# First attention's value products spread over four heads, with two feed-forward weights made three-valued later and the values' weights split later

## The chip, the cores and the metric

The kernel runs on all 8 NeuronCores of one Trainium2 chip. Two cores share one of the 4 batch elements; every weight goes to all cores, and no core waits for another. The metric is the device time in microseconds (us) of the slowest core, and the figure for a kernel is the median of its runs. Five engines work on a core: TensorE (PE in the rows, with its weight loads as PEld), VectorE (DVE), ScalarE (ACT), GpSimd (POOL) and SyncE (SP), which here only issues transfers.

## The reference, cut to what matters

```python
h = concat(patch_tokens, text_tokens)                       # 709 tokens x 256 per batch element
h = h + L0_attn(layernorm(h))   # 32 query heads of 16 dims, 8 key/value groups, causal, two softmaxes per output head
h = h + L0_ffn(layernorm(h))    # gate, up, down: three-valued weights, rounded activations
h = h + L1_attn(layernorm(h))   # 16 heads of 64, softmax over the queries
h = h + L1_ffn(layernorm(h))    # w1, w2: three-valued weights

def _weight_quant(w):                                       # "three-valued"
    scale = 1.0 / clip(mean(abs(w)), 1e-05)
    return clip(round(w * scale), -1.0, 1.0) / scale

# _L0_attn_ref
qkv = x @ Wqkv
scores = einsum('bhqd,bhkd->bhqk', q, k) / sqrt(HD);  aw = softmax(where(causal, scores, -inf))
attn = einsum('bhqk,bhkd->bhqd', aw[:, :, 0] - lam * aw[:, :, 1], v) * (1.0 - LAMBDA_INIT)
y = transpose(attn @ Wproj).reshape(...);  return y @ Wproj
```

## The kernel before

The program is a row of stages, each an nc.Block in which every engine has its own written order; at the end of a stage all engines meet. The stages are `stage_embed` (tokens), `stage_qkv`, `stage_heads` (first attention), `stage_proj`, the first feed-forward (`stage_ffn`, second=False), `stage_attn1`, and the second feed-forward. Semaphores order the work within a stage.

`stage_embed` loads six weights, all but the first by `load_ffn_weights` (L306); ScalarE sums their absolute values (`sizes`, L458), W1's last.

`stage_qkv` projects six tiles of 128 tokens in `TILE_ORDER` (2, 0, 1, 3, 4, 5). Beside that it makes five weights (GATE, UP, W1, DOWN, W2) three-valued: ScalarE's `round_up` (L915), VectorE's two clips (L900, L902), sixteen or so transposes of TensorE after tiles 1 to 5 (`jobs_after`, L848; `turn_weights`, L969), and two evacuations, one by ScalarE (L922) and one by VectorE (L905). SyncE writes each projected tile to DRAM in three transfers (L858 to L860) and, behind the tiles 0 and 1, loads the first two of eight groups back in another layout (`load_group`, L195: four query heads, keys, values). GpSimd splits group 0 into bfloat16 parts (`split`, L211: four operations on queries and keys together, L221 to L227, then eight copies, L230 to L237).

`stage_heads` has 8 groups of QH = 4 heads, so 32 heads; n numbers the head, g the group, r = n mod 4. For each head TensorE makes scores A (query by key, L1285) in five tiles through three banks, from which VectorE takes each row's maximum (L1170, L1175), two heads ahead. `negate` (L1180) splits the negated maxima into two bfloat16 parts (L1186, L1189, VectorE), TensorE turns them (`turn_m`, L1263), ScalarE copies them (L1103), and TensorE makes scores B (key by query, L1296) with the maximum already subtracted, in five tiles through two banks; ScalarE takes the exponential (L1123) and writes e. `turn_q` (L1258, L1099) turns the query three heads ahead. When the four heads of a group have e, GpSimd clears what lies above the diagonal (`cut`, L1065), and TensorE multiplies e by the values (`pv`, L1300) in ten pieces; a piece has eight matmuls, for four heads at 32 columns of the array each. The order of TensorE is written out in `period` (L1332): a step u does A tile u, B tile u - 1, at u = 2 `turn_q`, at u = 3 `turn_m`, and then a piece of `pv` if `PIECES_AT` and `PV_STEP` (L795, L796) say so. Before, they place no piece at r = 0, four at r = 1 (512, 384, 256 and 128 columns), three at r = 2 (197 each) and three at r = 3 (197, 197, 69). After the steps stand `turn_k` at r = 0 and `turn_o` at r = 1 (four transposes) and r = 2 (two), which turn the output of the group before; these share a bank with `turn_m`, and so wait for ScalarE's copy of it.

SyncE loads the rest of the groups in this stage, and then all that the second attention needs (`load_attn1`, L124), Wv and Wc included.

`stage_proj` turns the heads' output, multiplies by Wproj, writes it to DRAM, reads it back in the other layout (L1425, L1435), and turns and multiplies six tiles again. GpSimd splits weights of the second attention (`weight_parts`, `value_upper`, `value_rest`). `stage_ffn` ends with VectorE's `last_hidden` (L1700), TensorE's down product, and the statistics of the next norm.

## Time and profile before

| | us |
|---|---|
| median of 3 runs | 491.03 (486.95 to 499.24) |
| the profiled execution, slowest core's time | 490.21 |
| its span, first to last instruction (core 2) | 488.5 |
| spans of the 8 cores | 482.3 to 488.5 |
| PE, DVE, ACT, POOL busy | 398.4, 345.6, 302.6, 182.6 |

Times in the rows are counted from the span's start. By the timeline the stages begin at about: qkv 43.5, heads 75.1, proj 250.4, first feed-forward 274.0, second attention 319.1, second feed-forward 452.6. A row of the timeline has start, duration, engine, line, operation, tiles, the count of merged instructions, and in brackets how long the engine had been idle and what released it.

### The profile page before, as it was taken

What the parts mean: (1) busy time and instruction counts of PE and PEld (TensorE: products, weight loads), DVE (VectorE), ACT (ScalarE), POOL (GpSimd) and SP (SyncE); (2) the same over time, 40 slices, a digit from 0 to 9 for tenths busy, and PEclk for the clock granted to TensorE, in tenths of its full rate; (3) what the DMA queues carried; (4) which work ended last, traced back from release to release, by engine and by line L of the source; (5) the groups of instructions that cost most, each with busy time, mean ns of one, the idle gap of its engine ahead of it and who ended that gap; (6) DMA issues with size and microseconds to landing.
All of it is one profiled execution on the core that took longest, in us unless ns stands there. A gap on an engine that the chain in (4) does not pass through costs nothing. (4 is left out here: it accounts for less than half of the span.)

```text
span 488.5 us, 9370 instructions; the slowest of 8 cores (482.3 to 488.5 us)
## 1 busy us (share of the span) xinstructions
PE 398.4 (82%) x3244; PEld 254.2 (52%) x3247; DVE 345.6 (71%) x1154; ACT 302.6 (62%) x588; POOL 182.6 (37%) x323
## 2 busy tenths in 40 slices
PE   0897976889899898898976567578999999998235
PEld 0485653545454454554444324377777777765014
DVE  3778885898898988978433785667666666663793
ACT  1376761998887887877601666636565665564474
POOL 7100067644837548303451035143454543311100
PEclk9955995799999999999987777989999999999655
DMA  8990356668910000000003000010000000000000
GB/s 185 311 219 4 77 115 99 66 72 177 211 12 1 3 3 2 0 1 3 1 1 119 1 1 0 1 54 1 3 1 0 2 2 1 0 2 1 1 1 32
DMA packets 65969, 21.84 MB, mean 45 GB/s; under 512 B 53939, under 2 KB 63562, under 8 KB 65922
## 3 DMA queue, kind: packets, MB, share of 16 engines
q1 hardware_dynamic: 64650, 19.77, 19.5%
q10 hardware_dynamic: 1272, 1.48, 1.3%
q8 instruction: 26, 0.43, 0.4%
q14 instruction: 21, 0.17, 0.1%
HBM read 17.76 MB, written 3.48 MB: 43 GB/s over the span
## 5 line engine op out<-in xcount | busy, mean ns | idle before, releaser
L1123 ACT ACTIVATE heads_e<-heads_psB 128x512 f32<-128x512 f32 (+3 forms) x160 | 85.8, 560 | 24.6 <-PE heads_psB L1296 22.9
L2173 ACT ACTIVATE attn_e<-attn_masked_scores,attn_negm 128x709 f32<-128x709 f32 (+5 forms) x96 | 58.6, 613 | 44.6 <-DVE attn_negm L2216 44.4
L2216 DVE CUSTOM_DVE_ANT_0 attn_masked_scores<-attn_psS,raw_stack 128x709 f32<-128x709 f32 (+5 forms) x96 | 49.4, 560 | 20.1 <-PE attn_psS L2314 10.1
L1296 PE MATMUL heads_psB<-heads_qT,heads_kT 98*128 98x197 bf16 (+2 forms) x320 | 56.9, 268 | 8.0 <-ACT heads_e L1123 7.9
L1175 DVE CUSTOM_DVE_ANT_0 heads_masked<-heads_psA,raw_mask 128x454 bf16<-128x454 f32 (+3 forms) x128 | 50.7, 423 | 13.9 <-PE heads_psA L1285 13.7
L1285 PE MATMUL heads_psA<-heads_kT,heads_qT 96*128 96x454 bf16 (+6 forms) x256 | 56.6, 305 | 1.5 <-ACT heads_qT L1099 1.0
L1315 PE MATMUL heads_psO<-heads_e,heads_v 128*32 128x197 f32 (+5 forms) x640 | 49.9, 370 | 0.4 <-POOL heads_e L1069 0.4
L1170 DVE TENSOR_REDUCE heads_mpart<-heads_psA 128x1 f32<-128x512 f32 x64 | 41.4, 651 | 3.2 <-PE heads_psA L1285 3.1
L1069 POOL TENSOR_SCALAR_AFFINE_SELECT heads_e<-heads_e 128x512 f32<-128x512 f32 (+5 forms) x54 | 28.2, 562 | 37.3 <-ACT heads_e L1123 37.3
L1296 PEld LDWEIGHTS heads_psB<-heads_qT,heads_kT 98*128 98x128 bf16 x320 | 26.7, 99 | 26.9 <-ACT heads_qT L1103 10.5
L1285 PEld LDWEIGHTS heads_psA<-heads_kT,heads_qT 96*128 96x128 bf16 (+1 forms) x256 | 20.0, 103 | 29.7 <-DVE heads_mpart L1170 14.1
L1099 ACT ACTIVATE heads_qT<-heads_psM 96x768 bf16<-96x768 bf16 x32 | 25.6, 801 | 9.5 <-PE heads_psM L1260 9.5
L1949 POOL TENSOR_TENSOR attn_q_rest<-raw_raw,attn_q_upper 128x710 fp32r<-128x710 f32 x7 | 11.8, 1692 | 37.8 <-DVE attn_q_upper L1944 37.8
L1103 ACT ACTIVATE heads_qT<-heads_psM 2x710 bf16<-2x710 bf16 x32 | 24.2, 756 | 2.8 <-PE heads_psM L1267 1.9
L1175 DVE CUSTOM_DVE_ANT_0 heads_masked<-heads_psA,raw_mask,heads_mpart 128x128 bf16<-128x128 f32 x64 | 24.3, 380 | 0.0
L1315 PEld LDWEIGHTS heads_psO<-heads_e,heads_v 128*32 128x32 f32 x640 | 16.9, 108 | 12.0 <-issue 9.3
L2314 PE MATMUL attn_psS<-raw_raw 64*128 64x454 f32 (+3 forms) x128 | 20.5, 414 | 1.9 <-DVE attn_negm L2216 1.9
L1055 POOL TENSOR_TENSOR all_att<-heads_w 128x128 f32<-128x128 f32 (+1 forms) x16 | 6.2, 389 | 41.6 <-DVE heads_w L1212 41.6
L2378 PE MATMUL attn_psO<-attn_e,raw_rest 128*64 128x355 f32 (+5 forms) x168 | 18.9, 344 | 0.0
L2173 ACT ACTIVATION_READ_ACCUMULATOR attn_e<-attn_masked_scores,attn_negm 128x1 f32 (+1 forms) x96 | 18.1, 188 | 0.0
L1260 PE MATMUL heads_psM<-all_ident,raw_stack 128*96 128x128 bf16 x192 | 17.3, 230 | 0.9 <-DVE heads_kT L1199 0.9
L1766 ACT ACTIVATE ffn_sg<-ffn_psG,ffn_tk 128x512 f32<-128x512 f32 x18 | 11.9, 683 | 8.7 <-PE ffn_psU L1880 7.9
(400 smaller groups left out, 992.4 us busy)
## 6 DMA issues: line engine op xcount, KB each, us to landing
front_w<-in_L_ffn_w SPq DMA_DIRECT2D x2, 1024.0 KB, 16.4
q_scratch<-qkv_o SPq DMA_DIRECT2D x6, 256.0 KB, 2.1
raw_raw<-q_scratch SPq DMA_DIRECT2D x32, 48.0 KB, 3.2
front_w<-in_L_ffn_w_gate SPq DMA_DIRECT2D x1, 1024.0 KB, 12.0
front_w<-in_L_ffn_w_up SPq DMA_DIRECT2D x1, 1024.0 KB, 15.9
front_w<-in_L_ffn_w_down SPq DMA_DIRECT2D x1, 1024.0 KB, 16.2
all_wc<-in_L_attn_Wc SPq DMA_DIRECT2D x1, 1024.0 KB, 13.8
all_wq<-in_L_attn_Wq SPq DMA_DIRECT2D x2, 512.0 KB, 16.0
```

Of the source, the lines that this page charges most:

```text
L1069: pool.affine_select(out=block, in_=block, compare_op=ALU.is_ge, fill=0.0, base=0, pattern=[[0, r1 - r0], [1, min(P, cols)]], channel_mult ...
L1099: act.activation(qT[0:96, r, :], psQ[0:96, 0:TP], ACT.Copy).then_inc(s_qT, 1)
L1103: act.activation(qT[96:98, r, 0:T + 1], psMb[96:98, 0:T + 1], ACT.Copy).then_inc(s_mT, 1)
L1123: act.activation(e[:, s, r, B_AT[u]:B_AT[u] + B_COLS[u]], psB[:, (r + u) % 2, 0:B_COLS[u]], ACT.Exp, scale=HD ** -0.5).then_inc(s_exp, 1)
L1170: last = dve.tensor_reduce(far, scores, AX.X, ALU.max, negate=True)
L1175: last = dve.tensor_tensor_reduce(masked[0:rows, M_AT[i]:M_AT[i] + cols], scores, mask[0:rows, end - cols:end], -1.0, far if k0 else 3e38, ...
L1285: last = pe.matmul(psA[0:rows, bank, at:at + cols], qT[0:96, r, Q_AT[i]:Q_AT[i] + rows], kT[0:96, s, k0:k0 + cols], start=True, stop=True)
L1296: last = pe.matmul(psB[:, (r + u) % 2, at:at + cols], kT[:, s, j * P:(j + 1) * P], qT[:, r, q0:q0 + cols], start=True, stop=True)
L1315: last = pe.matmul(psO[32 * r:32 * r + 32, bank, c0:c0 + cols], v[:, s, j, :], e[:, s, r, at:at + cols], start=(j == 0), stop=final)
L2173: act.activation(e[0:rows, s, hh, E_AT[j]:E_AT[j] + w], masked[0:rows, u % 4, 0:w], ACT.Exp, bias=negm[0:rows, s, u:u + 1], scale=-1.0, ac ...
L2216: dve.tensor_tensor_reduce(masked[0:rows, u % 4, 0:w], psS[0:rows, b0:b0 + w], mask[0:rows, K_AT[j]:K_AT[j] + w], -1.0, 3e38, ALU.add, ALU ...
L2314: last = pe.matmul(psS[0:rows, at[hh]:at[hh] + 2 * Q_OWN[j]], kk[dims[hh], s, keys], q[dims[hh], s, :].rearrange("p (two n) -> p two n", t ...
```

## The change

It has five parts.

1. `stage_embed` and `stage_qkv` no longer load, sum or convert W1 and W2; three weights are left, whose six jobs follow the tiles 1 to 3.
2. Keys and values go to DRAM in one transfer per tile. Group 0 is loaded behind the second tile stored, group 1 behind the fourth (with only three landings awaited); their values are loaded in `stage_heads`. Group 0's split is halved: VectorE does the four first operations behind tile 3, GpSimd the eight copies.
3. In `stage_heads` the far pieces of `pv` come first, three at r = 0 (steps 3, 4, 5), three at r = 1 (steps 1, 2, 3), then one near piece at r = 2 (512 columns, step 2) and three at r = 3 (384, 256, 128, steps 1, 2, 3); group 7 keeps the old order of pieces. `negate` moves from VectorE to GpSimd, which runs it between the cuts and the halves of each split. VectorE copies each half of the output in another head. `turn_o` has two transposes at r = 1 and four at r = 2.
4. Behind the loads for the second attention SyncE loads W1 and W2 where Wv and Wc were; ScalarE sums them behind its last exponential, one small matmul and three small VectorE operations follow at the end, and `stage_proj` makes them three-valued: two `round_up`, four clips, 32 transposes in four jobs (two before the first z tile, one after the third and the fifth), four evacuations by ScalarE. z tiles use three banks instead of four.
5. Wv and Wc are loaded in the first feed-forward, and GpSimd splits the first parts of Wv at its end.

```diff
-        self.ks = dram("k_scratch", [TP, 128])
-        self.vs = dram("v_scratch", [TP, 128])
+        self.kvs = dram("kv_scratch", [2, TP, 128])
...
+SPLIT_BEHIND = 3
+
+LOAD_BEHIND = {0: 1, 1: 3}
+STORED_BEFORE = {0: 2, 1: 3}
...
-                sizes(W1)
...
-PIECES_AT = [0, 0, 4, 7, 10]
-PV_STEP = 1
+PIECES_AT = [0, 3, 6, 7, 10]
+PV_STEP = (3, 1, 2, 1)
...
-        order = [GATE, UP, W1, DOWN, W2]
-        SUMMED = [GATE, UP, DOWN, W1]
...
+        order = SUMMED = [GATE, UP, DOWN]
+        jobs = wide_jobs(GATE, k.gateT) + wide_jobs(UP, k.upT) + tall_jobs(DOWN, k.downT)
+        jobs_after = lambda t: [n for n in (2 * t - 2, 2 * t - 1) if 0 <= n < len(jobs)]
...
                     for g in range(GROUPS):
-                        if tiles_read(g) == t + 1:
-                            heads.load_group(sp, g)
+                        if LOAD_BEHIND.get(g) == i:
+                            sp.wait_ge(s_stored[0], 32 * STORED_BEFORE[g])
+                            heads.load_scores(sp, g)
...
-                heads.split(pool, 0, heads.s_step)
+                heads.split(pool, 0, heads.s_step, 1)
...
+                    if i == SPLIT_BEHIND:
+                        dve.wait_ge(heads.s_init, 2)
+                        heads.split(dve, 0, heads.s_step, 0)
...
+                def negate(n):
+
+
+                    s = n % 2
+                    if n >= 4 * NG:
+                        return
+                    pool.wait_ge(s_max, AU * n + AU)
+                    if n >= 2:
+                        pool.wait_ge(s_M, n - 1)
+                    pool.tensor_copy(mS[:, s, :, 0], negm[:, s, :]).then_inc(s_mh, 1)
+                    pool.wait_ge(s_mh, n + 1)
+                    pool.tensor_tensor(mS[:, s, :, 1], negm[:, s, :], mS[:, s, :, 0], ALU.subtract).then_inc(s_mS, 1)
...
+                    negate(4 * g + 2)
+                    if g + 2 < NG:
+                        pool.wait_ge(s_Q, 4 * g + 4)
+                        front.split(pool, g + 2, front.s_step, 0)
+                    negate(4 * g + 3)
+                    if g + 2 < NG:
+                        front.split(pool, g + 2, front.s_step, 1)
+                    negate(4 * g + 4)
...
+                for n, unread in enumerate((k.w1T, k.w2T)):
+                    act.wait_ge(k.s_late[n], 16)
+                    act.activation(unread[:, :, :].rearrange("p a b -> p (a b)"), k.late[n], ACT.Abs, accum_out=k.late_sum[:, n:n + 1]).then_inc(s_lsum, 1)
...
-                            if has_pv and 0 <= u - PV_STEP < PIECES_AT[r + 1] - PIECES_AT[r]:
-                                pv(g - 1, 1 - s, PIECES_AT[r] + u - PV_STEP)
+                            if has_pv and 0 <= u - PV_STEP[r] < PIECES_AT[r + 1] - PIECES_AT[r]:
+                                pv(g - 1, 1 - s, PIECES_AT[r] + u - PV_STEP[r])
...
+                round_up(0)
                 for c in range(DC):
                     act.wait_ge(s_Y, 2 * c + 2)
                     act.activation(yT[:, c, 512:T], psY[:, 2 * c + 1, 0:T - 512], ACT.Copy).then_inc(s_yT[c], 1)
+                round_up(1)
+                for n in range(2):
+                    act.wait_ge(s_lt, n + 1)
+                    act.activation(jobs[n][2], psW[n], ACT.Copy).then_inc(s_lev, 1)
...
+                    if t + 1 in LATE_BEHIND:
+                        n = 2 + LATE_BEHIND.index(t + 1)
+                        pe.wait_ge(s_lev, n)
+                        turn_late(n)
...
+                if not second:
+
+                    pool.wait_ge(k.s_values, 16 * (DC + 1))
+                    for n in range(2):
+                        k.value_upper(pool, n, s_wvu)
+                        k.value_rest(pool, n, s_wvu, n + 1, s_wvr)
```

## Rows read from the trace of the kernel before

**Rows 1.** The page's TensorE clock in 40 slices of 12.2 us, in tenths.
```profile
PEclk9955995799999999999987777989999999999655
```

**Rows 2.** Windows without and with value products: length, busy time of each engine, clock, transfers.
```profile
92.00:108.60 16.60, 13.01 (x127) 8.12 (x125) 15.51 (x68) 15.68 (x29) 8.36 (x17) 1.00 0.62 67
158.00:175.00 17.00, 15.69 (x176) 8.51 (x173) 15.11 (x63) 13.82 (x25) 10.73 (x18) 1.00 0.01 3
```

**Rows 3.** Timeline of the end of embed and of qkv, until the heads begin.
```profile
42.36 0.48 DVE L625 SCALAR_TENSOR_TENSOR all_h_res<-embed_ps_im,embed_dqh,embed_pos 99x256 f32<-99x256 f32 x1
43.05 0.19 ACT L461 ACTIVATION_READ_ACCUMULATOR front_tern<-front_w 128x1 f32 x1
...
62.10 1.05 PE L975 MATMUL qkv_ps_w<-all_ident,front_tern 128*128 128x128 bf16 x16
...
64.98 0.99 POOL L221 TENSOR_TENSOR raw_stack<-raw_raw,raw_zero 128x480 bf16<-128x480 f32 x1 [20.40 <-DMA raw_raw<-v_scratch]
...
67.22 1.85 POOL L225 TENSOR_TENSOR raw_stack<-raw_rest,raw_zero 128x480 bf16<-128x480 f32 x1
...
68.46 1.03 PE L963 MATMUL qkv_ps_kv<-front_wqkv,qkv_xT 128*128 128x256 f32 x4
...
71.17 0.83 POOL L230 TENSOR_TENSOR raw_stack<-raw_stack,raw_zero 128x384 bf16<-128x384 bf16 x1
...
73.94 0.26 POOL L237 CAST raw_stack<-raw_rest 128x96 bf16<-128x96 f32 x1
...
74.34 0.45 SPq L860 DMA_DIRECT2D v_scratch<-qkv_o  x1
...
75.23 0.85 PE L1255 MATMUL heads_psM<-all_ident,raw_stack 128*98 128x128 bf16 x6 [3.73 <-PEq L850]
```

**Rows 4.** Timeline: the first B tile of head 0, of heads 20, 21, 22 and 24.
```profile
86.54 0.61 PE L1296 MATMUL heads_psB<-heads_qT,heads_kT 98*128 98x512 bf16 x1
...
184.02 0.38 PE L1296 MATMUL heads_psB<-heads_qT,heads_kT 98*128 98x512 bf16 x1 [0.48 <-ACT heads_e L1123]
...
188.35 0.38 PE L1296 MATMUL heads_psB<-heads_qT,heads_kT 98*128 98x512 bf16 x1
...
194.52 0.38 PE L1296 MATMUL heads_psB<-heads_qT,heads_kT 98*128 98x512 bf16 x1
...
204.09 0.38 PE L1296 MATMUL heads_psB<-heads_qT,heads_kT 98*128 98x512 bf16 x1 [0.48 <-ACT heads_e L1123]
```

**Rows 5.** Timeline: an exponential and a far piece at r = 3, a near piece at r = 1.
```profile
180.66 0.60 ACT L1123 ACTIVATE heads_e<-heads_psB 128x512 f32<-128x512 f32 x1 [0.39 <-PE heads_psB L1296]
...
180.89 0.54 PE L1315 MATMUL heads_psO<-heads_e,heads_v 128*32 128x197 f32 x8
...
188.66 1.06 PE L1315 MATMUL heads_psO<-heads_e,heads_v 128*32 128x512 f32 x8
```

**Rows 6.** Groups by line: shapes, count, busy time, mean ns of one, idle before.
```profile
L918 ACT ACTIVATE front_w<-front_w,front_magic,front_scale 128x2048 f32<-128x2048 f32 x5 | 10.4, 2087 | 0.0
...
L900 DVE TENSOR_SCALAR front_w<-front_w 128x2048 f32<-128x2048 f32 x5 | 6.8, 1354 | 0.0
...
L1949 POOL TENSOR_TENSOR all_wv_rest<-all_wv,all_wv_upper 128x512 fp32r<-128x512 f32 x3 | 3.8, 1278 | 0.2
```

**Rows 7.** One line's durations in ns, min/median/max, with first and last start.
```profile
L1186 DVE CAST heads_mS<-heads_negm x32: 159/168/1024, 83.6 to 234.8; 128x6 bf16<-128x6 f32 x32
```

**Rows 8.** Timeline: the end of heads, and proj's return from DRAM and end.
```profile
248.81 0.32 POOL L1055 TENSOR_TENSOR all_att<-heads_w 128x64 f32<-128x64 f32 x1 [1.08 <-DVE heads_w L1212]
...
262.20 1.09 PE L1513 MATMUL proj_psT<-all_identf,proj_z 128*128 128x128 f32 x4 [3.65 <-DMA proj_z<-y_scratch]
...
273.50 0.30 ACT L1489 ACTIVATE all_token_sd<-all_token_stats,all_epsc 128x6 f32<-128x6 f32 x1 [1.30 <-DVE all_token_stats L1476]
```

**Rows 9.** Timeline: the end of the first feed-forward.
```profile
308.42 1.89 POOL L1855 TENSOR_TENSOR ffn_hq<-ffn_hr,ffn_uc 128x1024 bf16<-128x1024 f32 x1 [4.96 <-ACT ffn_hr L1781]
...
313.56 0.43 DVE L1707 TENSOR_SCALAR ffn_hq<-ffn_hr 128x512 bf16<-128x512 f32 x1 [0.17 <-ACT ffn_hr L1781]
```

More of the change, by code:

```diff
@@ L185, in __init__ @@
         self.s_lam = k.sem(ctx, "lam_loaded")
-        self.s_stored = k.sem(ctx, "projections_stored")
+        self.s_stored = [k.sem(ctx, f"projections_stored{n}") for n in range(2)]
         self.stack = k.sb(ctx, "stack", [P, 2, NT, 5, ST], BF16)
@@ L209, in constants, with split @@
         pool.wait_ge(self.s_init, 2)
-    def split(self, eng, g, step):
+    def split(self, eng, g, step, half=None):
         s, n = g % 2, 4 * g
-        eng.wait_ge(self.s_raw[g], 96)
+        eng.wait_ge(self.s_raw[g], 80 if g in LOAD_BEHIND else 96)
         zeros = lambda n: self.zero[:, :].unsqueeze(2).unsqueeze(3).to_broadcast([P, NT, n, HD])
@@ L265, in __init__ @@
         self.heads = heads
-        self.s_w = [k.sem(ctx, f"w_loaded{i}") for i in range(6)]
+        self.s_w = [k.sem(ctx, f"w_loaded{i}") for i in range(W1)]
         self.s_wqkv = k.sem(ctx, "wqkv_loaded")
@@ L810, in causal_mask, with wide_jobs, tall_jobs @@
                        pattern=[[-1, P]], channel_multiplier=1).then_inc(s, 1)
+def wide_jobs(i, dst):
+    return [(i, [(c, kc, c * P) for c in range(FC)], dst[:, kc, :]) for kc in range(DC)]
+def tall_jobs(i, dst):
+    return [(i, [(c, 4 * half + kc, kc * D + c * P) for kc in range(4) for c in range(DC)],
+             dst[:, 4 * half:4 * half + 4, :].rearrange("p a c -> p (a c)")) for half in range(2)]
 def stage_qkv(k, front):
@@ L1216, in _ @@
                 maxima(0, 0, lambda u: None)
-                maxima(1, 1, lambda u: negate(0, 0, u))
+                maxima(1, 1, lambda u: None)
                 def period(g):
@@ L1268, in turn_m, with turn_o @@
                     last.then_inc(s_M, 1)
-                def turn_o(g, half):
-                    c0, c1 = ((0, 4), (4, 6))[half]
+                def turn_o(g, n):
+                    c0, c1 = ((0, 4), (4, 6))[halves_of(g)[n]]
                     for c in range(c0, c1):
-                        last = pe.transpose(turned(g, half)[:, (c - c0) * P:(c - c0 + 1) * P], oT[:, c * P:(c + 1) * P], k.identf[:, :])
+                        last = pe.transpose(turned(g, n)[:, (c - c0) * P:(c - c0 + 1) * P], oT[:, c * P:(c + 1) * P], k.identf[:, :])
                     last.then_inc(s_oturn, 1)
@@ L1300, in pv @@
                 def pv(g, s, piece):
-                    j, q0, cols, at = PIECES[piece]
+                    pieces, diagonal = pieces_of(g), diagonal_of(g)
+                    j, q0, cols, at = pieces[piece]
                     if piece == 0:
@@ L1378, in _ @@
                 pe.wait_ge(s_on, 2 * (NG - 3) + 2)
-                for half in range(2):
-                    pe.wait_ge(s_oT, 2 * (NG - 2) + half + 1)
-                    turn_o(NG - 2, half)
+                for n in range(2):
+                    pe.wait_ge(s_oT, 2 * (NG - 2) + n + 1)
+                    turn_o(NG - 2, n)
                 for piece in range(len(PIECES)):
@@ L1388, in _ @@
                 turn_o(NG - 1, 1)
+                pe.wait_ge(s_lsum, 2)
+                pe.matmul(psB[:, 0, 0:2], k.onesf[:, :], k.late_sum[:, :], start=True, stop=True).then_inc(s_ltot, 1)
 Y_PIECES = ((0, 512), (512, T))
 Z_EARLY = P * T // D // P
+Z_BANK = [t % 3 for t in range(TILES)]
+LATE_BEHIND = (3, 5)
 def stage_proj(k):
@@ L1441, in _ @@
                     k.weight_parts(pool, m, s_upper, 2 * m, s_rest)
-                for n in range(2):
-                    k.value_upper(pool, n, s_upper)
-                    k.value_rest(pool, n, s_upper, 5 + n, s_rest)
             @block.vector
@@ L1522, in project @@
                     last.then_inc(s_mm, 1)
+                for n in range(2):
+                    turn_late(n)
                 turn(0)
```

247 lines of the change are left out of this document (143 added, 104 removed).

## The prediction

> **What bounds the kernel now.** The views were read in this order: the spans of the cores, which are close together, so that one core can stand for all; the timeline at the stages' ends, because every engine waits there and a stage costs what its last engine takes; then windows and the timeline inside the heads, the longest stage that the change touches; last the groups by line for prices. The chain of waits on the page reaches back only through the last stage, and the change leaves that stage alone.
>
> At the end of qkv the reader sees who is last. TensorE's last projection ends at 69.5, GpSimd's split at 74.2, SyncE's last issue at 74.8, and TensorE's first transpose of the heads comes at 75.2 [rows 3]. So SyncE's queue ends this stage, with GpSimd 0.6 before it.
>
> In the heads, without value products, ScalarE is busy 15.68 of 16.60 us and TensorE 13.01; with them TensorE is busy 15.69 of 17.00 and ScalarE 13.82 [rows 2]. A group (here heads 20 to 23, r = 0 to 3) takes 204.09 - 184.02 = 20.07 us: 4.33 at r = 0, 6.17 at r = 1, and 9.57 for r = 2 and 3 together, 4.8 each [rows 4]. TensorE's own work in it is 15.69 / 17.00 x 20.07 = 18.5. The bound thus changes within a group: ScalarE (15.68 / 16.60 x 4.15, with the way over TensorE and back: about 4.2 a head) where there is no value product, TensorE where four pieces stand together. At r = 3 it is neither: an exponential waited 0.39 because a value piece stood ahead of its B tile [rows 5].
>
> In proj TensorE waits 3.65 us for the return from DRAM [rows 8], and the clock is in part granted at its lower level, 1.2 instead of 2.4 GHz, in the slices from 73 to 98 and from 244 to 305 [rows 1].
>
> **The change part by part.** Times are of the profiled execution: span 488.5, 490.2 with what lies around it, 0.8 below the median.
>
> Embed: the sum of W1 goes. It was ScalarE's last work, ending at 43.24; VectorE ended at 42.84 [rows 3]. Gain 0.4, not the 1.9 of the whole operation, as VectorE is next.
>
> Qkv: gone are two `round_up` of 2.09, four clips of 1.35 [rows 6], 32 transposes (2.1 by the row of sixteen [rows 3]) and four evacuations. TensorE made its last sixteen transposes but for a tail of 2 us after the last tile; one batch stood ahead of it. Its last product then ends at 69.5 less most of 1.05: 68.6. ScalarE and VectorE copy the tile (0.7, estimate from 256 columns in 0.48), and SyncE issues two transfers of 0.45: 70.2. SyncE's queue must not be behind by then: from its old end, 74.8, go six issues of 0.45 (keys and values together), two value loads of about the same, and, since group 1 waits for a store that is long issued, one landing of up to 1.8: 74.8 - 2.7 - 0.9 = 71.2, with the landing 69.4. I take 70.2, between them and where TensorE puts it. GpSimd: group 0 is loaded earlier by a store and the values, some 1.1 before the 64.98 of the row; VectorE does its four operations at 0.7 (estimate from the same 0.48), 63.9 to 66.7, and GpSimd its eight copies in 74.20 - 71.17 = 3.0 [rows 3], to 69.7. VectorE then is 2.8 us late for nothing: its next copy is the fifth tile's, whose product ends at 66. So SyncE stays last and the heads begin at 70.6 instead of 75.2: 4.6 gained. Bounds: 3.6 (71.2 and 0.4 for the meeting) and 5.5 (68.6, and half of what follows).
>
> The way into the heads, from 75.2 to the first B tile at 86.5 [rows 3, 4], keeps its 11.3, less 0.3 for `negate` leaving VectorE between two heads' maxima (bounds 0 and twice the 0.17 and 0.17 of its pair). Group 1's first half now is on GpSimd ahead of head 0's `negate`: four operations of about 1.1 from 72.0, to 76.5, where the first B tile comes at 81.6 and needs `negate` some 2.5 before. Covered by about 2.5; beyond, every us would delay all heads.
>
> Heads: TensorE's sum of work does not change; 18.5 is the floor, which would give 1.55 a group, 11 us over the seven groups with value products. What it gives depends on where pieces stand. Prices [rows 5]: 512 columns 1.06, 197 columns 0.54, of which 0.48 counts where pieces overlap the next tile; by the line between them 384 0.8, 256 0.6, 128 0.4, 69 0.25 (estimates). `turn_k` took 0.85 at the lower clock [rows 3], so 0.45 at the higher; I take the same for four output transposes and half for two. Old r = 1 was TensorE's alone: 6.17 less pieces of 2.7 less 0.45 leaves 3.0 a head for its own steps.
> - r = 0: 3.0 + 3 x 0.48 + 0.45 = 4.9, less up to 0.3, as the end of one head and the tiles of the next interleave without waits: 4.7 (before 4.33). The pieces stand at steps 3 to 5, behind the B tiles that ScalarE needs first, so TensorE's sum decides.
> - r = 1: pieces 197, 197, 69 from step 1, then two transposes that wait for ScalarE's copy of the maxima: the picture of old r = 2 and 3, so 4.8 (before 6.17).
> - r = 2: 512 columns at step 2 make the third exponential start 0.5 late; then the copy, four transposes, two A tiles: 4.95.
> - r = 3: 384 columns at step 1, where old r = 3 had 197, delay the second exponential 0.3 more, and nothing there catches up: 4.8 + 0.3 = 5.1.
> The sum is 19.55 against 20.07: 0.5 a group, though group 1 (which turned no output) gains less: 6.5 x 0.5 = 3.2 in all. Bounds: 11 (the floor), and -3 (0.4 lost a group, if `turn_o`'s wait at r = 2 adds to the 512). I take 3.2, nearer to the measured r = 2 and 3 than to the floor.
>
> `negate` on GpSimd: GpSimd is busy 10.73 of 17.00 [rows 2], so 12.7 a group; four pairs of small operations at about 0.5 add 2, 14.7 of 19.5. What is queued behind each is a cut or half a split; TensorE's `turn_m` waits for it. The tightest is that of head 4g + 3 behind the first half (4.4 us), itself behind the cut (3.4, estimate: six clears at 0.57): ready about 9 us into the group, wanted at 4.7 + 4.8 + 2.5 = 12.0. Hidden. For VectorE it takes away 32 casts whose time runs from 0.16 to 1.02 us [rows 7]; VectorE was off the path there, so nothing is gained.
> The Trainium skill ("SBUF — State Buffer", section "SBUF: two separate sides") says that VectorE and GpSimd share a port pair as an exclusive lock, the loser blocked for the whole instruction. The 1.02 beside a median of 0.17 for six columns agrees with it [rows 7].
>
> The heads' end: group 7's near and far order stays. ScalarE's two sums (about 4 us) lie beside the last products. One small matmul and three small VectorE operations (0.5) follow the last output; GpSimd's last addition, 0.32 [rows 8], covers part: 0.3 lost, bounds 0 and 0.8.
>
> Proj: ScalarE gets 2 x 2.09 and four evacuations of 1024 columns at half of that, VectorE 4 x 1.35, TensorE 4 x 0.53 (half of 1.05) [rows 3, 6]. `round_up(0)` and the first clip lie under the Y products, `round_up(1)`, clips and two jobs under the return from DRAM, in which TensorE idles 3.65 before 262.2 [rows 8]; ScalarE, with 2.09 and two evacuations in it, overruns it by about 0.2. The two other jobs stand between the last tiles: TensorE 2 x 0.53, and ScalarE's evacuation of 1.0 comes ahead of tile 4 and ahead of the table load and the root that end the stage. Together 1.7 lost; bounds 0.5 (only TensorE's half hidden) and 3.5 (both evacuations and a table load of over 1 fully on the path). GpSimd's two value parts that leave were hidden.
>
> First feed-forward: 2 MB of transfers lie under 45 us of work. GpSimd's last rounding ends at 310.3, and its four operations (two at 1.28 [rows 6], two at half: 3.8) end at 314.1, before the next stage's 319.1; but VectorE's two halves of `last_hidden`, on the path at 313.0 and 313.6 [rows 9], now stand beside them. In qkv a GpSimd operation beside VectorE's clips took 1.85 instead of 0.99 [rows 3]. I take 0.3 lost, bounds 0 and 0.8.
> By the Trainium skill's lock (same section) the first of the two could be blocked for a whole GpSimd operation of 1.28 us, which would make the loss 1.3 and the sum 1.0 higher.
>
> Sum: -0.4 - 4.6 - 0.3 - 3.2 + 0.3 + 1.7 + 0.3 = -6.2. 490.2 - 6.2 = 484.0.
>
> **Rivals.** B, TensorE reaches its floor in the heads. For it: pieces are spread evenly, and the idle 0.39 shows stalls that a better place removes. Against: 384 columns still stand ahead of the second B tile. Heads -11 instead of -3.2: 490.2 - 14.0 = 476.2, so 476.
> C, the clock. TensorE was idle 3.65 us before 262.2 and 3.7 before 75.2, and the granted clock fell to its lower level around each. New work (two jobs) fills part of the first gap, and the second shrinks to 2 us. If the clock stays up, what TensorE does in the 6 us behind 262.2 takes half (3 gained), and of the 11 us into the heads some 2 go: 484.0 - 3 = 481, or 479 with both.
> D, slower: GpSimd becomes the pacer. Place: `negate` of head 4g + 3 behind the split. If GpSimd's operations are stretched beside VectorE as 0.99 to 1.85, the half takes 8.2 instead of 4.4, and this with the cut ends at 12.5 against 12.0 wanted; it decides from there, and then each of the six groups with a split loses 1 to 3 us: 484.0 + 12 = 496. Against: in the heads that same operation took 0.99 again and again.
> E, the spread does nothing: `turn_o` and the large pieces give back at r = 0, 2 and 3 all that r = 1 gains (0 instead of -3.2), and proj loses its upper bound: 484.0 + 3.2 + 1.8 = 489.
>
> **How the numbers follow.** Forecast 0.50 (its own range 481 to 488), B 0.14, C 0.16, D 0.06, E 0.14. The time is 484.0. The range 477 to 490 takes in most of B's side, C and E. About 2% (9.8 us) is what a measurement of this kernel tells from no change, so faster means below 481.2: B, 0.09 of C and 0.05 of the forecast: 0.28. Slower means above 500.9: the tail of D, 0.03. The rest, 0.69, is within 2%.
>
> **What would show it.** In the changed profile: the heads' first transpose at 70 to 71, SyncE's issue last before it; B tiles of a group 4.7, 4.8, 4.95, 5.1 apart; GpSimd's `negate` ready 2 us before `turn_m`; ScalarE's evacuations ahead of the last z tiles, proj 25 us long; `last_hidden` at most 0.3 longer. It is wrong if a group takes under 19 or over 20.3 us, if a wait on GpSimd's `mS` appears before `turn_m`, or if the clock row changes at 256 to 270.

## The result: 0.8% shorter, where 1.3% was forecast

The changed kernel takes 0.9923 of the time of the one before (95% interval 0.9903 to 0.9943), which is 3.8 us on 491.03; the median of its 22 runs is 486.09 us. The forecast, 484.0 on 490.2, is a ratio of 0.9874. So the direction was right, the change is real and under 2%, and 2 to 3 us of the expected 6.2 are missing. Two later measurements of the same kernel gave 0.9917 and 0.995.
Where they are missing is read best from the mean of the eight cores, since the cores of one run differ by 6 to 12 us. Stage lengths here run from TensorE's first matmul in a stage to its first in the next. "Before" is the mean of two traces (the kernel before, and the experiment e6_table_before, which touches only heads 0 to 3; rows on the heads are from the first alone), "changed" of three traces of the changed kernel.

| us, mean over 8 cores | before | changed | difference | forecast |
|---|---|---|---|---|
| start of qkv | 42.41 | 41.71 | -0.7 | -0.4 |
| qkv | 30.90 | 27.30 | -3.6 | -4.6 |
| first transpose to first B tile | 11.31 | 10.66 | -0.65 | -0.3 |
| heads 0 to 3 | 17.78 | 19.12 | **+1.3** | 0 |
| head 4 to the end of the heads | 146.16 | 143.52 | -2.6 | -2.9 |
| proj | 26.1 | 27.6 | +1.5 | +1.7 |
| first feed-forward | 41.1 | 42.1 | **+1.0** | +0.3 |
| second attention | 138.3 | 138.8 | +0.5 | 0 |
| second feed-forward | 30.3 | 30.15 | -0.2 | 0 |
| sum | | | -3.45 | -6.2 |

The cores of one trace differ in some of these stages by the granted clock: proj took 24.5 to 28.0 us before and 23.8 to 29.2 after, the first feed-forward 39.0 to 43.3 and 39.7 to 42.7. Between the end of head 3 and the end of the heads they agree within 0.3, so only there are tenths of a microsecond safe.

**The profile after**, of its slowest core, 5 (span 485.4 us). First the page's TensorE clock, as in [rows 1]:

```profile
PEclk9965995799999999999987888979999999999656
```

Three slices from 267 us on read 8 instead of 7; the stages there also begin some 5 us earlier than before.

The end of qkv, as in [rows 3] (timeline):

```profile
67.50 1.03 PE L1006 MATMUL qkv_ps_kv<-front_wqkv,qkv_xT 128*128 128x256 f32 x4
...
70.95 0.26 POOL L269 CAST raw_stack<-raw_rest 128x96 bf16<-128x96 f32 x1
...
71.13 0.45 SPq L911 DMA_DIRECT2D kv_scratch<-qkv_o  x1
...
72.34 0.51 PE L1326 MATMUL heads_psM<-all_ident,raw_stack 128*98 128x128 bf16 x6 [3.81 <-PEq L902]
```

SyncE is still the last engine, 0.4 behind GpSimd, and TensorE again waits 3.8 us. The second group's loads, whose wait reaches back to a landing, stand ahead of the stores of the last two tiles. On the eight cores of this trace that wait of TensorE is 2.3 to 3.9 us.

A steady stretch of the heads with value products, as the second of [rows 2] (length, busy PE, PEld, DVE, ACT, POOL, clock, transfers), and the B tiles that open heads 20 to 24, as in [rows 4]:

```profile
147.00:164.00 17.00, 15.98 (x185) 9.10 (x184) 14.60 (x62) 14.46 (x25) 10.57 (x26) 1.00 0.01 2
```
```profile
180.39 0.38 PE L1367 MATMUL heads_psB<-heads_qT,heads_kT 98*128 98x512 bf16 x1 [0.38 <-ACT heads_e L1188]
185.09 0.38 PE L1367 MATMUL heads_psB<-heads_qT,heads_kT 98*128 98x512 bf16 x1
189.88 0.38 PE L1367 MATMUL heads_psB<-heads_qT,heads_kT 98*128 98x512 bf16 x1
194.85 0.38 PE L1367 MATMUL heads_psB<-heads_qT,heads_kT 98*128 98x512 bf16 x1
200.03 0.38 PE L1367 MATMUL heads_psB<-heads_qT,heads_kT 98*128 98x512 bf16 x1 [0.38 <-ACT heads_e L1188]
```

TensorE is busy 15.98 of 17.00 us, where it was 15.69. The four heads take 4.70, 4.79, 4.97 and 5.18, 19.64 together; forecast were 4.7, 4.8, 4.95 and 5.1.

The opening of head 0, first in the kernel before, then in the changed one (timelines of ScalarE and TensorE):

```profile
85.73 0.76 ACT L1103 ACTIVATE heads_qT<-heads_psM 2x710 bf16<-2x710 bf16 x1 [1.93 <-PE heads_psM L1267]
86.50 1.28 ACT L1123 ACT_TABLE_LOAD   x1
87.80 1.08 ACT L1123 ACTIVATE heads_e<-heads_psB 128x512 f32<-128x512 f32 x2
```
```profile
82.20 0.76 ACT L1169 ACTIVATE heads_qT<-heads_psM 2x710 bf16<-2x710 bf16 x1 [1.73 <-PE heads_psM L1338]
...
83.01 0.61 PE L1367 MATMUL heads_psB<-heads_qT,heads_kT 98*128 98x512 bf16 x1
...
83.72 1.28 ACT L1188 ACT_TABLE_LOAD   x1 [0.76 <-PE heads_psB L1367]
...
85.01 1.08 ACT L1188 ACTIVATE heads_e<-heads_psB 128x512 f32<-128x512 f32 x2
```

Before, ScalarE loads the table of the exponential at once behind its copy of the maxima, beside the first B tile (86.54 in [rows 4]), and the exponential starts 1.26 behind that tile. After, the load waits for the tile, and the exponential starts 2.00 behind it. Nothing in the prediction touches this.

The end of the first feed-forward, as in [rows 9]:

```profile
307.44 1.51 ACT L1905 ACTIVATE ffn_hr<-ffn_hm,ffn_uc,ffn_col 128x512 f32<-128x512 f32 x2
...
308.27 1.29 POOL L2079 TENSOR_TENSOR all_wv_rest<-all_wv,all_wv_upper 128x512 fp32r<-128x512 f32 x1
308.37 1.80 DVE L1831 TENSOR_SCALAR ffn_hq<-ffn_hr 128x512 bf16<-128x512 f32 x2 [2.70 <-ACT ffn_hr L1905]
309.99 0.38 PE L2025 MATMUL ffn_psH<-all_ident,ffn_hq 128*128 128x128 bf16 x4 [2.63 <-DVE ffn_hq L1831]
```

Two operations that took 0.43 each before (the second is in [rows 9]) now fill 1.80: the first, due at 308.37, lasts 1.47 and ends 0.28 behind GpSimd's operation, and the second takes 0.41. TensorE's wait ahead of its transposes is 2.63 on seven of the eight cores, where it was 1.59 or 0.76.

The end of proj, as the last row of [rows 8] (ScalarE's last copy of a late weight, the table of the root, and the root):

```profile
267.98 1.02 ACT L1593 ACTIVATE all_w2T<-proj_psT 128x1024 bf16<-128x1024 bf16 x1 [1.27 <-PE proj_psT L1618]
269.02 1.28 ACT L1595 ACT_TABLE_LOAD   x1
270.31 0.30 ACT L1595 ACTIVATE all_token_sd<-all_token_stats,all_epsc 128x6 f32<-128x6 f32 x1
```

VectorE's last statistics end at 269.99. Before, ScalarE waited 1.30 for them and the root began 0.04 behind them; now it begins 0.32 behind, when the table load is done.

### The profile page after: what moved, and what is told of

It reads as the page before. It is cut to its first block and busy times, and to the rows that moved or that the text cites. A ratio compares the mean times of both kernels' runs of the same rounds, so it can differ in the third digit from the quotient of the medians.

```text
span 485.4 us, 9408 instructions; the slowest of 8 cores (478.0 to 485.4 us)
## 1 busy us (share of the span) xinstructions
PE 397.4 (82%) x3247; PEld 253.9 (52%) x3247; DVE 335.6 (69%) x1091; ACT 305.0 (63%) x592; POOL 187.8 (39%) x384
## 5 line engine op out<-in xcount | busy, mean ns | idle before, releaser
L1188 ACT ACTIVATE heads_e<-heads_psB 128x512 f32<-128x512 f32 (+3 forms) x160 | 84.3, 559 | 24.2 <-PE heads_psB L1367 22.4
L1244 DVE TENSOR_REDUCE heads_mpart<-heads_psA 128x1 f32<-128x512 f32 x64 | 39.2, 651 | 4.3 <-PE heads_psA L1356 4.0
L1112 POOL CAST heads_mS<-heads_negm 128x6 bf16<-128x6 f32 x32 | 6.4, 199 | 55.6 <-DVE heads_negm L1249 55.6
```

Source lines behind the costliest of these rows:

```text
L1188: act.activation(e[:, s, r, B_AT[u]:B_AT[u] + B_COLS[u]], psB[:, (r + u) % 2, 0:B_COLS[u]], ACT.Exp, scale=HD ** -0.5).then_inc(s_exp, 1)
L1244: last = dve.tensor_reduce(far, scores, AX.X, ALU.max, negate=True)
```

## Two theories, and what they expect

Theory A: the missing time went into waits that the change made at the edges: the table load in head 0, a block of VectorE by GpSimd at the end of the first feed-forward, and the granted clock behind both. Theory B: the moved work itself is late, the negated maxima on GpSimd behind a split, the transfers of Wv and Wc in the feed-forward, and the steps of the heads give back what the spread gains.

## Experiments

**e1_table.** The two waits go back to where the kernel before had its one.

```diff
+                for stored in front.s_stored:
+                    act.wait_ge(stored, 32 * FIRST_STORES)
                 for n in range(3):
                     q_out(n, n)
                 m_out(0, 0)
...
-                for stored in front.s_stored:
-                    act.wait_ge(stored, 32 * FIRST_STORES)
                 for g in range(NG):
                     period(g)
```

> The changed kernel with one edit: ScalarE's two waits for the stored projections stand ahead of its first copy in the heads again, not between its fourth copy and the first exponential. Theory A (the table load of the exponential took over the wait for the first B tile): the table load starts within 0.1 us of the end of the copy of the maxima, the first exponential 1.3 us behind the first B tile instead of 2.0, and head 0 takes about 0.7 less on every core (5.85 becomes 5.15 where the clock is back early, 6.55 becomes 5.85 where it isn't); the rest of the program is as long as before. Theory B (head 0 is long because GpSimd makes the negated maxima behind a split): head 0 keeps 5.85 to 6.55.

Timeline, core 4:

```profile
80.10 1.28 ACT L1190 ACT_TABLE_LOAD   x1
...
80.14 0.61 PE L1366 MATMUL heads_psB<-heads_qT,heads_kT 98*128 98x512 bf16 x1
...
81.40 1.08 ACT L1190 ACTIVATE heads_e<-heads_psB 128x512 f32<-128x512 f32 x2
```

The load starts before the tile, the exponential 1.26 behind it. Head 0 takes 5.17 (mean over the cores) instead of 6.35, and heads 0 to 3 17.58 instead of 19.15. Theory A holds, with twice its size. The load itself is 0.74 of the 1.57; the rest goes with the granted clock. It comes back 1.9 to 5.0 us behind the first B tile of head 0 in e1. In the changed kernel that was 2.2 to 2.3 us on the two cores where head 0 took 5.85, and 6.9 us and more on five of the others. Head 1 takes 4.14 on all cores, where it took 4.14 to 4.93.

**e6_table_before**, the counterpart: the kernel before with that wait moved behind the fourth copy.

> The kernel before with one edit: ScalarE's wait for the stored projections stands behind its fourth copy, between it and the first exponential, where the changed kernel has it. Theory A (the table load takes over the wait for the first B tile): the table load starts 0.7 behind the first B tile instead of at its start, head 0 takes 0.7 to 1.4 more than its 5.1 to 5.5, and heads 0 to 3 together 18.5 to 19.3 instead of 17.8. Theory B (a wait for a transfer that has long landed costs nothing): 17.8.

Timeline, core 0:

```profile
84.49 0.75 ACT L1103 ACTIVATE heads_qT<-heads_psM 2x710 bf16<-2x710 bf16 x1 [1.80 <-PE heads_psM L1267]
85.99 1.28 ACT L1123 ACT_TABLE_LOAD   x1 [0.74 <-PE heads_psB L1296]
```

Head 0 takes 6.48 instead of 5.20, heads 0 to 3 take 19.49 instead of 17.78. That is more than the 18.5 to 19.3 expected, and the load starts 0.69 behind the first B tile on all eight cores. The place of the wait alone makes the whole loss, in either kernel, and one wait does it (the changed kernel has two).

**e3_negate and e4_places** each undo one part of the heads, **e11_undone** both (cuts; in e3 both operations of `negate` are VectorE's again, with their waits).

```diff
-                    pool.tensor_copy(mS[:, s, :, 0], negm[:, s, :]).then_inc(s_mh, 1)
+                        dve.tensor_copy(mS[:, s, :, 0], negm[:, s, :]).then_inc(s_mh, 1)
```
```diff
-PIECES_AT = [0, 3, 6, 7, 10]
-PV_STEP = (3, 1, 2, 1)
+PIECES_AT = [0, 0, 4, 7, 10]
+PV_STEP = (1, 1, 1, 1)
```

> The changed kernel with the old places of the value pieces alone (none at r = 0, four at r = 1, three at r = 2 and at r = 3, all from step 1), far pieces still first. Theory A (the spread is what makes a group shorter): a group takes 20.0 to 20.4 instead of 19.64 (r = 0 about 4.3, r = 1 about 5.7 with four far pieces and the turn of the output, r = 2 about 5.1, r = 3 about 5.1), some 3 us over the stage. Theory B (the group is shorter because the cast of the maxima left VectorE): a group keeps 19.6 to 19.7.

> The changed kernel with the negated maxima split by VectorE again, as before; all else as changed. It tells what shortens a group with value products from 20.06 to 19.64 us. The last run has shown that the new places of the pieces alone carry 0.14 of it (19.78 without them). Theory A (the order, far pieces first with the turns of the output as two and four, carries the rest, 0.28): a group keeps 19.6 to 19.7. Theory B (the cast and the subtraction that left VectorE carry it): a group takes 19.9. On head 0: with the table load as the cause of its length it keeps 5.85 to 6.55; were it GpSimd's late maxima, it would take 5.1 to 5.2. The way from the first transpose to the first B tile gets at most 0.3 longer.

> The changed kernel with the old places of the value pieces and with the negated maxima on VectorE, so both parts undone. Singly they lengthened a group by 0.14 and 0.20 and group 1 by 0 and 0.68. If they act on the same wait (VectorE frees the banks of the scores too late at r = 2), a group takes 19.8 to 19.9; if they add up, 20.0, the 20.06 of the kernel before; what is left to 20.06 belongs to the order of the pieces and the turns of the output.

| us | heads 4 to 7 | a steady group | its r = 0, 1, 2, 3 | last four heads and end |
|---|---|---|---|---|
| before | 19.53 | 20.06 | 4.32, 6.18, 4.80, 4.77 | 26.31 |
| e11: new order alone | 19.45 | 19.78 | 4.32, 5.19, 5.09, 5.18 | 25.71 |
| e4: order, maxima on GpSimd | 19.33 | 19.78 | 4.32, 5.14, 5.15, 5.18 | 25.71 |
| e3: order, new places | 20.03 | 19.84 | 4.70, 4.80, 5.17, 5.17 | 25.98 |
| changed: all three | 19.35 | 19.64 | 4.70, 4.79, 4.97, 5.17 | 25.98 |

From head 4 to the stage's end this is 146.16, 144.07, 143.94, 145.20 and 143.52. So what stays changed in e11 brings 2.1 of the 2.6: far pieces first, two turns of the output at r = 1 instead of four, VectorE's copies of the output in other heads. These three are called the order here; no run takes them apart. The new places alone lose 1.1 on top of it, the maxima on GpSimd alone gain 0.1, and only both together gain 0.55. The expectations missed this: e4's 19.78 and e3's 19.84 each lie between the two theories, e11's 19.78 just under its lowest figure, and group 1 lost 0.68 in e3. Theory B falls for head 0, which keeps 6.50 in e3.

Why the places need `negate` on GpSimd is seen in e3, core 2, in head 5 and again in head 22 (timelines; TensorE's last row is `turn_q`):

```profile
104.87 1.09 POOL L253 TENSOR_TENSOR raw_rest<-raw_raw,raw_stack 128x480 f32<-128x480 f32 x1
105.08 0.90 DVE L1205 TENSOR_TENSOR heads_lt<-heads_lt 128x1 f32<-128x1 f32 x1
...
107.10 1.09 POOL L257 TENSOR_TENSOR raw_rest<-raw_rest,raw_stack 128x480 f32<-128x480 f32 x1
...
107.69 0.53 DVE L1243 TENSOR_TENSOR heads_mS<-heads_negm,heads_mS 128x6 bf16<-128x6 f32 x1
...
108.27 0.31 PE L1331 MATMUL heads_psM<-all_ident,heads_mS 70*2 70x70 bf16 x3 [0.48 <-DVE heads_mS L1243]
...
189.25 0.51 POOL L264 COPY raw_stack<-raw_stack 128x384 bf16<-128x384 bf16 x1
...
189.34 0.43 DVE L1263 TENSOR_TENSOR heads_rc<-heads_rc,heads_coef 128x8 f32<-128x8 f32 x1
...
189.80 0.29 DVE L1267 TENSOR_TENSOR heads_w<-heads_psM,heads_rc 128x128 f32<-128x128 f32 x1
...
190.15 0.54 PE L1324 MATMUL heads_psM<-all_ident,raw_stack 128*96 128x128 bf16 x6
```

and the same operation of head 22 in the changed kernel:

```profile
189.92 0.17 DVE L1272 TENSOR_TENSOR heads_rc<-heads_rc,heads_coef 128x8 f32<-128x8 f32 x1
...
190.12 0.29 DVE L1276 TENSOR_TENSOR heads_w<-heads_psM,heads_rc 128x128 f32<-128x128 f32 x1
...
190.52 0.50 PE L1331 MATMUL heads_psM<-all_ident,raw_stack 128*96 128x128 bf16 x6
```

An operation on one element takes 0.90 beside GpSimd's 1.09, and one on eight takes 0.43 beside a copy of 0.51 instead of 0.17; `turn_q` comes 0.84 behind the head's first B tile instead of 0.64. The groups give a check of their own: in e3, r = 2 takes 5.22 in groups 2 to 5, in which GpSimd splits a later group, and 4.97, as in the changed kernel, in group 6, where nothing is left to split. So it is not VectorE's own work that costs there, but its meeting with the split. On GpSimd, `negate` waits for VectorE's maxima (0.68 us of idle time at 111.29, core 5) and holds the second half of the split back for as long; that this is why the two meet less is argued from the order and not tested.

**e2_gap** moves the four operations on the values' weights to an idle time, **e5_lock_before** makes the kernel before do as the changed one does.

```diff
+                    if not second and t == TL - 1:
+                        pool.wait_ge(k.s_values, 16 * (DC + 1))
+                        for n in range(2):
+                            k.value_upper(pool, n, s_wvu)
+                            k.value_rest(pool, n, s_wvu, n + 1, s_wvr)
                     if not second and 1 <= t < TL:
                         n = t - 1
```

> The changed kernel with one edit: GpSimd's four operations on the values' weights stand ahead of its last rounding of a hidden row in the first feed-forward (where it had 4.96 us of idle time), not behind it. Theory A (the operation of 1.29 us on GpSimd blocked VectorE's first half of the last hidden row, and the longer idle time of TensorE then cost clock in the next stage): the two halves on VectorE take 0.43 each again, the first feed-forward is 1.0 shorter (42.65 becomes 41.6 on most cores), the granted clock at the start of the second attention falls for 3.4 us instead of 6.8, and that stage takes 138.2 instead of 139.1; 1.9 in all. Theory B (the loads of Wv and Wc in that stage cost the time): nothing changes, since they are where they were. A loss by operations of VectorE in the new place stays below 0.5.

> The kernel before with one edit: GpSimd's first two pairs of value parts leave proj and stand at the end of the first feed-forward, behind its last rounding; all loads stay where they were. Theory A (contention of GpSimd and VectorE there): the first feed-forward is 1.0 longer, VectorE's first half of the last hidden row takes about 1.4 instead of 0.43, and the second attention takes 139.1 instead of 138.2. Theory B (the loads of Wv and Wc, which here stay in the heads, are the cause): both stages keep their length.

In e2 both halves take 0.43, and the stage 41.90 on nearly every core. In the changed kernel it took 42.65 on six cores and 41.0 on two; the mean gains 0.3. The cores with 41.90 have the lower clock in the same three stretches of the stage as the six with 42.65, so like is compared with like there: 0.75. The second attention takes 138.1 on three cores and 139.1 on five. In e5 the halves take 1.37 together on core 1, TensorE's wait for them grows from 0.76 to 1.37, and the stage from 39.37 to 39.70; the second attention keeps 138.2. So the block is real in both kernels, adds 0.6 or 1.0 to TensorE's wait, and costs 0.3 to 0.75 by the moment at which the two engines meet, not the 1.0 expected. The rest of the +1.0 in the first table goes with the clock: without the block, the cores of the kernel before take 39.4 where it falls twice in the stage and 41.9 or 43.3 where it falls three times. The part of theory A that put the second attention's loss on it falls: there is none in e5. Theory B's transfers fall too: in e2 they are where they were.

**e8_warm** asks whether the clock follows TensorE's idle times. **e9_both** has the edits of e1 and e2 and no extra matmuls; **e10_best** and **e14_longer** add some to it. The edit of e10:

```diff
+                for _ in range(4):
+                    pe.matmul(psT[:, 2, :], k.ident[:, :], k.gateT[:, 0, 0:512], start=True, stop=True)
                 for n in range(2):
                     turn_late(n)
+                for _ in range(4):
+                    pe.matmul(psT[:, 0, :], k.ident[:, :], k.gateT[:, 0, 0:512], start=True, stop=True)
                 turn(0)
...
+                if not second:
+                    pe.wait_ge(s_sg, 2 * TL)
+                    pe.wait_ge(s_hm, 2 * TL)
+                    for _ in range(12):
+                        pe.matmul(psG[:, 0, :], k.ident[:, :], k.gateT[:, 0, 0:512], start=True, stop=True)
```

In e14 the second four are nine. e8 has the same three places and four more, without the edits of e1 and e2.

> The changed kernel with extra matmuls of 512 columns on TensorE, whose results nobody reads, in seven of its idle times: 9 at the end of qkv, 7 at the end of the heads, 4 and 4 in proj around the first two late jobs, 8 at its end, 6 at the start and 12 at the end of the first feed-forward. Theory A (the granted clock falls because of these idle times): the clock stays at its higher level over more of 245 to 320 and of 70 to 90 us, proj takes 24.5 to 26 instead of 27.9, the first feed-forward 39 to 41 instead of 42.2, the second attention 138.2 on all cores, and the whole is 3 to 8 us shorter than the changed kernel: 478 to 483. Theory B (the clock doesn't follow these idle times, or the extra work only comes in the way): each stage is as long as before or up to 1 us longer, and the whole 486 to 489.

> The changed kernel with both edits: ScalarE's two waits ahead of its first copy in the heads, and GpSimd's four operations on the values' weights ahead of its last rounding in the first feed-forward. By the single runs, heads 0 to 3 take 17.6 instead of 19.15 and the first feed-forward is 0.75 shorter on the cores where it took 42.65: 2.3 in all, so 483.8 where the changed kernel has 486.1. If the two losses are only moved to a later wait, it stays at 486.

> The changed kernel with the two edits of the run before (ScalarE's waits early, GpSimd's value parts in an idle time) and the extra matmuls kept where they paid: 4 and 4 in proj around the first two late jobs, 12 at the end of the first feed-forward. By the single runs: heads 0 to 3 in 17.6, proj 2 to 3 shorter than 27.9, the second attention 137.2 where it was 139.1, so 480 to 482 where the changed kernel has 486, and a ratio of 0.975 to 0.985 to the kernel before. If the clock in these stages is set by something else, proj and the second attention stay as they are and the ratio is 0.987 to 0.992.

> As the kernel with both edits and the extra matmuls in proj and at the end of the first feed-forward, with 9 instead of 4 matmuls between the second late job and the first z tile, where TensorE still idled 1.4 to 2.5 us. If proj's clock follows that idle time, proj is 1 to 2 us shorter than the 27.05 it had with 4, and the ratio to the kernel before 0.980 to 0.985. If the granted clock there is set by the work of the stage before, it stays at 26.5 to 27.5 and 0.985 to 0.989.

| us, mean over the cores | ratio to before (interval) | proj | proj and first feed-forward | second attention |
|---|---|---|---|---|
| changed | 0.9923 (0.9903 to 0.9943) | 27.95 | 70.2 | 138.99 |
| changed, e12 and e16 | 0.9917 and 0.995 | 27.89, 27.00 | 70.1, 68.8 | 138.83, 138.61 |
| e8_warm, six of the cores | 0.9864 (0.9797 to 0.9932) | 22.4 | 68.0 | 137.24 |
| e9_both | 0.9912 (0.9878 to 0.9947) | 28.88 | 70.8 | 138.73 |
| e10_best | 0.9869 (0.9818 to 0.992) | 27.05 | 69.4 | 137.25 on all cores |
| e14_longer | 0.9800 (0.9684 to 0.9915) | 26.14 | 68.9 | 137.26 on all cores |

In e8 extra matmuls fill the end of proj and the start of the first feed-forward, where TensorE had idled 4.6 us, so the border between the two moved; read them together. Its 68.0 is more than the 67 at most that the expected lengths add up to.

The first 6 us of the second attention, in the changed kernel (core 5) and in e14 (core 3), windows with the clock behind the five engines:

```profile
316.10:322.10 6.00, 5.97 (x27) 5.97 (x28) 3.76 (x10) 3.75 (x12) 4.29 (x13) 0.51 0.32 109
```
```profile
313.30:319.30 6.00, 5.23 (x39) 5.01 (x39) 3.78 (x11) 3.43 (x12) 4.56 (x15) 1.00 0.60 112
```

In the changed kernel TensorE idled 3.8 us ahead of this stretch and gets it at 1.2 GHz; with 12 matmuls in that gap it gets 2.4, the stretch holds 39 matmuls instead of 27, and every core has 137.25. So this stage's 138.2 or 139.1 is the clock's doing, whichever kernel, and its +0.5 goes with how long the lower clock lasts there.

In the other gaps the extra matmuls did little. In e8 those at the end of qkv gained nothing (the clock still fell for up to 17 us on most cores), and those at the end of the heads cost 0.43. In proj, e14's nine keep the clock up while the z tiles are made, on all eight cores; without them it falls there on 23 of the 24 cores of the changed kernel's three traces. Yet proj takes 26.1, and three cores of e1, which has no extra matmuls and on which the clock happened to stay up there, took 24.3 to 24.7. And together with the first feed-forward, e14's 68.9 is no less than the 68.8 of the changed kernel in e16. So a gain in proj is not shown, and the matmuls may cost what the clock gives back. e10 missed its expectation (proj 2 to 3 shorter, a ratio of at most 0.985), and e9 its full 2.3 us.

e10 and e14 have one more gain that nobody expected: the second feed-forward takes 28.7 and 28.95 instead of 30.15, with a higher clock at its end (core 1, from 472 to 477 us: 0.99 in e10, 0.63 in the changed kernel). The extra matmuls stand a whole stage ahead of it; why the clock comes back earlier is open. e14 has the lowest ratio of all, but rests on two runs, and its interval is wide and overlaps that of e10.

**e7_late24** puts the last two late jobs of proj one tile earlier.

> The changed kernel with the third and fourth late job of proj behind the second and fourth tile (before the tiles 3 and 5) instead of the third and fifth. If ScalarE's copy of the last job is what delays the table load and the root at the stage's end, the root is no longer ready after VectorE's last statistics, and the end is 0.3 to 0.6 earlier relative to the last z product; if the stage's loss is TensorE's own work and the clock, nothing changes beyond what the clock does from core to core.

The root begins 0.04 us behind VectorE's last statistics again, and 1.17 behind the last z product instead of 1.45, on all eight cores. So ScalarE's late copy costs 0.28 at the end of proj, close to the 0.3 to 0.6 expected. Proj as a whole takes 27.67, between the 27.0 and 27.95 of the unedited kernel: the clock moves the stage more than this edit.

**e12_changed, e13_table_timed, e15_table_again, e16_changed_again** time the mend of the table load beside the unedited changed kernel.

> The changed kernel itself, as the measure for the next two on the same chip: a ratio of 0.990 to 0.994 to the kernel before.

> The changed kernel with ScalarE's two waits ahead of its first copy in the heads, now timed. Theory A (the 1.6 us of head 0 are missing from the gain): the mean over the cores in undisturbed runs is 1.2 to 1.8 us below that of the changed kernel beside it, and the ratio 0.003 lower. Theory B (proj gives them back, since the clock there falls more often when it begins earlier): the mean is within 0.5 us, heads 0 to 3 take 17.6, and proj takes over 1 us more than in the changed kernel beside it.

> The changed kernel with ScalarE's two waits ahead of its first copy in the heads. Theory A (the 1.6 us of head 0 are missing from the gain): its mean over the cores is 1.2 to 1.8 us below that of the changed kernel beside it. Theory B (they are given back in proj): within 0.5 us of it, with proj over 1 us longer.

> The changed kernel beside it, as the measure: 3.4 to 4.2 us below the kernel before, in the mean over the cores.

e13 gave times of 494.84 to 501.25, none of which can be compared; e12 gave 0.9917 (0.9873 to 0.996). Side by side on one chip, e15 has 0.9874 (0.9845 to 0.9902) and e16 0.995 (0.9923 to 0.9977). The mean over cores and compared runs is 478.55 against 480.85: 2.3 us for two moved waits, more than the 1.2 to 1.8 expected. The 480.85 is 3.1 below the kernel before, a little less than the 3.4 expected. Proj doesn't give the gain back (27.09 against 27.00).

## Why the prediction was right and wrong, step by step

Three steps failed: the heads 0 to 3, which the sum put at nothing and which lost 1.3; qkv, forecast 1.0 too large; and the first feed-forward, +1.0 where +0.3 was expected.

- **Embed** (-0.4) and **the way into the heads** (-0.3): -0.7 and -0.65; both forecasts were small and too low.
- **Qkv** (-4.6, bounds 3.6 to 5.5): measured -3.6, the lower bound. The length after was right, 31.7 - 4.6 = 27.1 by its own sum and 27.3 measured, with SyncE last as forecast. (The first transpose, expected at 70 to 71, comes at 72.3 on core 5, whose qkv began late, and at 69.0 in the mean.) What failed is the length before: the sum stands on core 2, where qkv took 31.70, and the mean of that trace is 30.45.
- **Heads 0 to 3** (0): the step that failed most. The prediction counted instructions and durations and took head 0 over as it was. It didn't follow ScalarE's wait for the stores, which went from one in front of ScalarE's first copy to two behind its fourth. There a table load took over the wait for the first B tile: 1.3 lost by the table of stages, 1.6 and 1.7 by e1 and e6, of which 0.74 is the load and the rest the clock.
- **Spread** (-3.2): the sum was right (-2.6 with the end, against -2.9), and so were all four heads to within 0.1. The reason wasn't. The gain was put on pieces moved away from r = 1, while e11 gets 2.1 of it with the places of before: its r = 1 has four far pieces instead of four near ones and two turns instead of four, and takes 5.19 instead of 6.18. Which of these does it is not tested. The total came out right though this part of the reasoning didn't, which is luck.
- **`negate` on GpSimd**: "VectorE was off the path there, so nothing is gained" held for the old places (0.1) and not for the new ones, where it is worth 1.7 (145.20 - 143.52). That it would be ready ahead of `turn_m` was right, by 1.2 to 3.2 us from head 4 on and with no wait for it in any head, and so rival D falls. The tightest head of a group is r = 1, not r = 3.
- **Proj** (+1.7): +1.5, with ScalarE's evacuations ahead of the last z tiles and ahead of the root as forecast; the last one costs 0.28 by e7. The rest is not told apart from the clock, which spreads the stage over 4 us and more, so the agreement of the size shows little.
- **First feed-forward** (+0.3, bounds 0 and 0.8): +1.0 in the mean, outside the bounds, but only 0.3 to 0.75 of it is the block, inside them; the rest goes with the clock, which the sum left out. The mechanism was mis-read, too. The row taken as the price (1.85 instead of 0.99, a stretched operation) is not what happens to VectorE's half: the first half waits for GpSimd's operation to end, 1.47 instead of 0.43, where `last_hidden` was to be at most 0.3 longer. The Trainium skill ("SBUF — State Buffer", section "SBUF: two separate sides") has GpSimd and VectorE share a port pair with the loser blocked for the whole instruction; by that rule the loss was 1.3 in the prediction. The trace agrees with the mechanism: TensorE's wait grew by 1.0. The net cost by e2 is up to 0.75.
- **Second attention** (0): +0.5, by the clock, whose part in this stage e8, e10 and e14 show. Why the lower clock there lasts 3.4 us on one core and 6.8 on another is open.
- **Rivals.** B (the floor) and E (the spread gives nothing) fall with 19.64 a group. C didn't come true: the change's own jobs left gaps of 2.3 to 3.9 us ahead of the heads, and the clock still fell there and in proj. With extra matmuls the clock stays up in proj (e14) and in the second attention, where it is worth 0.95 or 1.85 us a core; that the gaps of proj are worth 3 us is not shown.
- Left open: what e2's move is worth in the whole. e9, with the edits of e1 and e2, shows 0.9912 where that of e1 alone (e15) shows 0.9874, in different runs on different chips.

## What to carry to other kernels

When a wait is moved, look at the instruction that comes next on that engine: a table load may stand there and take the wait over, and then its 1.28 us run behind the data instead of beside it. A small VectorE operation can cost what GpSimd is doing at that moment (0.90 instead of 0.15 here), so two changes that are worth nothing singly can be worth something together; undo them in pairs. Take the length of a stage over all cores before it is subtracted from, and compare cores on which the clock fell in the same places.

## What was not expected of the hardware

- The table load took over the exponential's wait for the first B tile when another wait (one in e6, two in the changed kernel) stood in front of that: it began 0.7 us behind the tile on all eight cores, and 0.04 ahead of it in the kernel before and in e1.
- A VectorE operation on one element took 0.90 us beside a GpSimd operation of 1.09, and 0.15 without (changed kernel).
- Twelve matmuls whose results nobody reads, in a gap of 3.8 us, shorten the next stage from 138.2 or 139.1 to 137.25 on every core.
